# A two-layer decoder with a routed last stage: one ScalarE copy and two pairs of TensorE products put elsewhere in the order of the expert passage

### What is the reference?

```python
def _L1_ffn_ref(x, up, gate, down, router, w_up_s, w_gate_s, w_down_s):
    b, t, c = x.shape
    x_ = x.reshape(b * t, c)
    logits = x_ @ router.T
    idx = jnp.argmax(logits, axis=-1)
    onehot = jax.nn.one_hot(idx, router.shape[0], dtype=x.dtype)
    u = jnp.einsum('bc,ehc->ebh', x_, up)
    g = jnp.einsum('bc,ehc->ebh', x_, gate)
    h = jax.nn.silu(g) * u
    ye = jnp.einsum('ebh,ech->ebc', h, down)
    y = jnp.einsum('ebc,be->bc', ye, onehot)
    ys = jax.nn.silu(x_ @ w_gate_s.T) * (x_ @ w_up_s.T) @ w_down_s.T
    return (y + ys).reshape(b, t, c)
...
x = _layernorm(x + _L1_ffn_ref(x, ...), axis=-1)
return x
```

### What was edited?

In ScalarE's program the first spare copy (`spare_ug(2)`, L1506) moves from ahead of the small copy AT16 (L1538) and of the gathered tokens' copy (`gathered(0, ...)`, L1510) to behind both; its expert's number is loaded earlier, between the two tanh of the shared expert (L1530). `spare_ug(4)` moves from ahead of the first hidden tanh (L1515) to behind the second gathered copy, and `spare_ug(6)` from ahead of the second hidden tanh to behind it. In TensorE's program the two calls of `residual5` (L1148) move from ahead of `shared_down` (L1135) to just behind the products that spread the ranks (L1185), ahead of `group_ug(0)` (L1104). The table HEAD_ACT follows the new order. The amount of work stays the same.

```diff
-HEAD_ACT = {name: n + 1 for n, name in enumerate(("sq", "yc", "ths0", "ths1", "ugx2", "at16", "xg0", "atr", "ugx4", "thm0", "xg1", "ugx6", "thm1", "hmT0",
+HEAD_ACT = {name: n + 1 for n, name in enumerate(("sq", "yc", "ths0", "ths1", "at16", "xg0", "ugx2", "atr", "thm0", "xg1", "ugx4", "thm1", "ugx6", "hmT0",
...
@@ TensorE
                 ins = mm(bank(AT_BANK, t * P, P), AT16[:, t:t + 1].to_broadcast([P, P]), ident16[:], start=True, stop=True)
             ins.then_inc(*head("at"))
+            residual5(0)
+            residual5(1)
             pe.wait_ge(sig["head_act"], HEAD_ACT["xg0"])
             group_ug(0)
             gather(1, ("far0", "far1"))
...
             group_down(0)
             group_down(1)
-            residual5(0)
-            residual5(1)
             shared_down()
             turn_hidden5(2)
             give_back(0)
@@ ScalarE
-            def spare_ug(n):
-
-                e = nc.scalar.value_load(EXPERT[0:1, n:n + 1], min_val=0, max_val=NE - 1)
+            def spare_expert(n):
+
+                return nc.scalar.value_load(EXPERT[0:1, n:n + 1], min_val=0, max_val=NE - 1)
+
+            def spare_ug(n, e=None):
+
+                e = spare_expert(n) if e is None else e
                 a = W_AT["ug"][0]
                 f(UGX[:, n, :], W[:, bass.ds(e * 512 + a, 512)], ACT.Copy).then_inc(*head(f"ugx{n}"))
...
             act.wait_ge(sig["head_pool"], HEAD_POOL["half"])
             shared_tanh(0)
+            act.wait_ge(sig["head_dve"], HEAD_DVE["expert"])
+            third = spare_expert(2)
             shared_tanh(1)
-            act.wait_ge(sig["head_dve"], HEAD_DVE["expert"])
-            spare_ug(2)
             act.wait_ge(sig["head_dve"], HEAD_DVE["at"])
             f(AT16[:], AT[:], ACT.Copy).then_inc(*head("at16"))
             gathered(0, 0, S)
+            spare_ug(2, third)
             act.wait_ge(sig["head_ps"], HEAD_PS["at"])
             f(ATR[:], bank(AT_BANK, 0, S), ACT.Copy).then_inc(*head("atr"))
-            spare_ug(4)
             hidden_tanh(0)
             gathered(1, S, PLACES)
+            spare_ug(4)
+            hidden_tanh(1)
             spare_ug(6)
-            hidden_tanh(1)
             hidden_copy(0)
             hidden_tanh(2)
```

### What does the profiler show before the change?

How to read it: one execution, slowest core, us unless ns; L and a number is a source line. 1 busy time by engine, 2 the same in 40 slices (tenths; PEclk the granted TensorE clock), 3 DMA queues, 4 the chain that set the end, 5 groups by cost and what they waited for, 6 DMA issues and landing times.

```text
span 185.4 us, 4373 instructions; the slowest of 8 cores (184.7 to 185.4 us)
## 1 busy us (share of the span) xinstructions
PE 164.4 (89%) x1629; PEld 104.4 (56%) x1629; DVE 138.7 (75%) x356; ACT 103.3 (56%) x235; POOL 92.8 (50%) x131
## 2 busy tenths in 40 slices
PE   6997969688999979999998778999999999999990
PEld 4476656454764657756877533444554566753580
DVE  7777574729779976897567886589899799859804
ACT  3167785342591473774733568889677663036720
POOL 8945744799523711000002527977877698038302
PEclk9999999999999999999999999999999999999997
DMA  4999999300000000000000000000000000000000
GB/s 84 223 223 269 339 352 340 132 5 0 4 4 0 0 0 5 0 0 4 0 4 4 0 0 0 5 0 0 0 5 0 0 0 4 0 0 2 4 0 28
DMA packets 2182, 9.45 MB, mean 51 GB/s; under 512 B 241, under 2 KB 1010, under 8 KB 1906
## 3 DMA queue, kind: packets, MB, share of 16 engines
q1 hardware_dynamic: 2018, 9.05, 16.9%
q10 hardware_dynamic: 144, 0.13, 0.4%
HBM read 9.05 MB, written 0.13 MB: 50 GB/s over the span
## 4 chain that ended last, share of the span: by engine, by line
PE 65%; DVE 20%; ACT 8%; issue 3%; POOL 2%; POOLq 0%; ACTq 0%; DVEq 0%
PE PS L980 8%; PE PS L563 4%; DVE NMW L2263 3%; PE PS L523 3%; PE PS L970 3%; PE PS L478 3%; PE PS L995 2%; PE PS L971 2%; DVE NMP L1854 2%; PE PS L572 2%; PE PS L1104 2%; PE PS L494 2%; PE PS L467 2%; PE PS L952 2%; PE PS L527 2%
## 5 line engine op out<-in xcount | busy, mean ns | idle before, releaser
L2263 DVE TENSOR_REDUCE NMW<-PS 128x1 f16<-128x512 f32 x32 | 20.7, 687 | 6.4 <-PE PS L952 5.8
L1233 ACT ACTIVATE AREA<-PS,LN_LIFT 128x512 f32<-128x512 f32 (+1 forms) x24 | 14.6, 634 | 18.1 <-PE PS L527 10.9
L1734 POOL TENSOR_TENSOR VP<-VP,AREA 128x512 f32<-128x512 f32 x16 | 20.4, 1277 | 6.7 <-ACT AREA L1462 6.1
L1462 ACT ACTIVATE AREA<-PS,LN_LIFT 128x512 f32<-128x512 f32 x32 | 20.3, 686 | 4.2 <-PE PS L971 3.9
L1854 DVE TENSOR_REDUCE NMP<-PS 128x4 f16<-128x512 f32 (+2 forms) x24 | 14.4, 626 | 4.7 <-PE PS L495 4.6
L1590 POOL TENSOR_TENSOR SM<-SM,powm 128x1 f32<-128x1 f32 (+1 forms) x11 | 6.6, 601 | 20.9 <-DVE SM L1795 20.8
L1589 POOL TENSOR_TENSOR SM<-SM,powm 128x1 f32<-128x1 f32 x2 | 1.1, 549 | 30.4 <-DVE SM L1795 30.4
L980 PE MATMUL PS<-AREA,VX 128*64 128x256 f32 x128 | 15.5, 385 | 0.0
L1730 POOL TENSOR_TENSOR VP<-AREA 128x512 f32<-128x512 f32 x8 | 10.1, 1266 | 6.7 <-ACT AREA L1462 6.6
L563 PE MATMUL PS<-AREA,VP 128*32 128x128 f32 (+1 forms) x288 | 12.4, 269 | 0.8 <-POOL AREA L1597 0.8
L970 PE MATMUL PS<-AREA,KHL 128*128 128x512 f16 x32 | 12.2, 383 | 0.9 <-ACT AREA L1455 0.9
(11 more groups left out here) (382 smaller groups left out, 436.3 us busy)
## 6 DMA issues: line engine op xcount, KB each, us to landing
W<-in_w SPq DMA_DIRECT2D x1, 3460.0 KB, 28.0
W<-in_w SPq DMA_DIRECT2D x1, 1888.0 KB, 18.5
AREA<-in_convrows SPq DMA_DIRECT2D x1, 768.0 KB, 12.8
AREA<-in_w SPq DMA_DIRECT2D x1, 512.0 KB, 7.6
R<-in_rows SPq DMA_DIRECT2D x1, 512.0 KB, 9.8
W<-in_w SPq DMA_DIRECT2D x1, 416.0 KB, 13.1
W<-in_w SPq DMA_DIRECT2D x1, 283.0 KB, 28.5
W<-in_w SPq DMA_DIRECT2D x1, 259.0 KB, 6.3
```

The source lines that it names most:

```text
L1233: f(PN[:, n % RING, 0:HG * nq], bank(4 + n % 2, 0, HG * nq), func, scale=scale, bias=bias).then_inc(*did("p"))
L1462: f(PX[:, c % 2, kt, :], bank(3 + (NK * c + kt) % 2), ACT.Exp, scale=float(XD) ** -0.5, bias=LN_LIFT[:]).then_inc(*did("px"))
L1734: g_.tensor_tensor(XS[:, c % 2], XS[:, c % 2], PX[:, c % 2, kt], ALU.add).then_inc(*did("xadd" if kt == NK - 1 else None))
L2263: v.tensor_reduce(NMW[:, c, m:m + 1], bank(1 + n % 2 if n else 3), AX.X, ALU.max, negate=True).then_inc(*did("xmax"))
```

### How fast was the old version?

| | before |
|---|---|
| median of 3 runs | 187.2 us (187.06 to 187.88) |
| profiled execution | 187.18 us |
| its span on the slowest core | 185.4 us (cores: 184.7 to 185.4) |
| PE busy | 164.4 us (89%) |
| DVE busy | 138.7 us (75%) |
| ACT busy | 103.3 us (56%) |
| POOL busy | 92.8 us (50%) |
| chain that ended last | PE 65%, DVE 20%, ACT 8%, issue 3%, POOL 2% |

### What was expected?

TensorE was taken to bound the kernel; 0.64 us falling away later, less 0.05 to 0.2 us lost at the first expert product, gave 0.45 to 0.6 us gained: 186.7 us, 0.5 under 187.2, range 186.2 to 187.4.

### What happened to the run time?

The edit hardly moved the run time (-0.33%).

| | before | after |
|---|---|---|
| median | 187.23 us (187.06 to 187.89, 22 runs) | 186.53 us (186.38 to 187.72, 22 runs) |
| ratio to before | | 0.9967, 95% interval 0.9956 to 0.9978 |
| profiled execution | 187.18 us | 187.21 us |
| its span on the slowest core | 185.4 us | 185.5 us |
| PE busy | 164.4 us (89%) | 165.6 us (89%) |

The account below looks back on a forecast made before the run.

Parts of the forecast that it names:

- The limit: From the rank-spreading products' start at 168.48 us, TensorE bounds the kernel, the chain of waits staying there for almost the whole passage.
- the worth of a product in it: Residual products moved out of their old, later place on TensorE: the 0.64 us they held there fall away.
- Start of the first expert product: Behind the moved residual products: start at 168.8 to 168.95 us against 168.76 before, 0.05 to 0.2 us lost.
- Its two terms: Ahead of the first expert product: rank products from 168.03 to 168.31 us, then residual products at their old 0.64 us.
- What falls away later: At the residual products' old place on TensorE: the 0.64 us that they held there.
- The danger on ScalarE: Spare copy and register load, some 0.9 us, push the second group's hidden-value copy to end near 175.2; needed about 175.35.

### Why was the prediction right, and which of its terms were off?

The main cause of the measured gain: TensorE had an idle piece of 0.45 us ahead of the rank-spreading products, because ScalarE did a spare weight copy of 0.63 us before the small copy that TensorE waited for. The timeline of before, core 4:

```profile
167.05 0.63 ACT L1506 ACTIVATE AREA<-W 128x512 f32 x1 [0.38 <-DVE AT L2380]
...
167.83 0.29 PE L1185 MATMUL PS<-ident,AT 128*128 128x128 f16 x2 [0.45 <-ACT AT L1538]
```

With that spare copy put behind, the rank-spreading products follow the gather at once. What is left is a shorter wait for the copy of the gathered tokens (0.36 us with ScalarE's new order alone), and the two residual products fill it. From the base product to the last instruction, on cores at or near the full clock, the kernel before takes 17.44 us; with ScalarE's new order alone 17.19 us; with the residual products moved alone 17.44 us; with both 16.82 us. So 0.25 us come from the order on ScalarE, nothing from the move of the residual by itself, and 0.37 us from the move once ScalarE is early. That is 0.62 us in all; the measured times are 187.23 and 186.53 us, ratio 0.9967 (0.9956 to 0.9978).

- **The limit was named rightly, the worth of a product in it was not.** The forecast said that TensorE bounds the passage behind the rank products, and held that a product moved away from there saves its full length on the chain. The first holds, the second does not (0.45 us for 0.64, below). In the trace after, nothing but TensorE stands in the chain from the base product to the final statistics, except 0.14 us of issue (time in which the profile shows no wait).
- **Start of the first expert product: wrong sign.** The forecast had it 0.05 to 0.2 us later than before; it came 0.12 us earlier (3.08 against 3.20 us behind the base product). Its two terms were too long for their new place. The rank products were put at 0.28 us, their duration before, when they followed an idle TensorE; running right behind the gather they hold the chain for 0.11 us. The residual products were put at 0.64 us; behind other products of the full 128x128 array they hold it for 0.50 us. These two terms make the forecast's 0.2 us; its lower value, 0.05 us, stands there without a sum. The Trainium skill, page "TensorE: Matmul & The Clock Gate", section "Architectural detail: the array is 16× 32×32, not 1× 128×128", says that TensorE can pull weight loads ahead of matmuls in flight. The trace after fits it: the residual's weight loads begin at 167.27 us, ahead of the rank products' modelled end at 167.49.
- **What falls away later: 0.45 us, not 0.64.** In the old place the weight load of the residual stood 0.20 us idle behind the down products, which use 32 columns of the array at a time. That time belongs to the place, not to the product: with the residual gone, the shared down product stands there and takes 1.09 us instead of 0.89.

The timeline of before, then of after, core 4, at that place:

```profile
175.08 0.52 PEld L1148 LDWEIGHTS PS<-Y,DIAG 128*128 128x128 f32 x4 [0.20 <-issue]
```

```profile
174.90 0.97 PEld L1135 LDWEIGHTS PS<-W,AREA 128*128 128x128 f32 x8 [0.20 <-ACT AREA L1530]
```

The releasers that the profile names for the idle time (in brackets) differ, but the 0.20 us is the same, also in the kernel in which only the residual moved. The Trainium skill, page "TensorEngine Tiling (Array Packing)", section "Key Properties", states that changing the tiling mode drains TensorE. The trace agrees in place and kind; that the drain is the whole of the 0.20 us was not measured apart. Where the products of after go the other way, from 128 columns to 32 (residual, then first expert products), no such idle time shows.

- **The errors nearly cancel, in part by luck.** Forecast: 0.64 less 0.05 to 0.2, that is 0.45 to 0.6 us, given as 0.5. Measured: 0.12 + 0.05 + 0.45 = 0.62 us. The residual's length was taken too long twice, by 0.14 us as a cost and by 0.19 us as a gain, and that mostly cancels by itself. The rank products were taken too long by 0.17 us as a cost alone; that the total still fell near the forecast is luck.
- **The danger on ScalarE did not come near.** The forecast let the copy of the second group's hidden values end 0.55 us later than before, just in time for its down product. It ended 0.19 us earlier (173.79 against 173.98 us on core 4). Its down products are the second half of the 0.88 us that begin at 174.09, so by estimate they start near 174.5, some 0.7 us later. Before, ScalarE had waited for TensorE just ahead of that copy, on core 4:

```profile
172.55 0.39 ACT L1515 ACTIVATE AREA<-PS 128x256 f32<-128x256 f32 x1 [0.56 <-PE PS L1104]
...
173.10 0.60 ACT L1550 ACTIVATE AREA<-PS 128x512 f32<-128x512 f32 x1 [0.17 <-PE PS L1142]
...
173.60 0.38 ACT L1520 ACTIVATE AREA<-PS 128x256 f32<-128x256 f32 x1
```

In the kernel after, these two waits, 0.56 and 0.17 us, are gone: the copies moved back took their place. They were in the trace of before and were left out of the estimate.

- **The other parts of the change carry nothing.** The change moves three spare copies on ScalarE and a register load, and of these only the first copy counts. With the register load put back right ahead of its copy the kernel took 186.48 us, and with the second and third spare copies back ahead of the tanh 186.52 us; the last instruction, counted from the base product, did not move (16.82 us in all three).

### What carries over to other kernels?

A short idle piece of the bounding engine has two uses that belong together: first let the other engine do what is waited for ahead of what is not, then fill what is left of the wait with work that has its inputs already. Done alone, the fill only moves cost from one place to another. When a product is moved, price it by its neighbours: here the 0.20 us that it cost behind products in another tile shape stayed with the place, and the next product paid it.

### What did the runs show of the hardware that was not expected?

- The load of an expert's number into a register of ScalarE took 0.48 us the first time in the passage and 0.28 to 0.29 us afterwards, with 0.15 to 0.17 us of register operations behind it. Where the copy ahead of it in the program had itself waited for TensorE, the load began only as that copy did, and the engine then stood idle ahead of the spare copy: 0.28 and 0.29 us with a later load (before, core 4), 0.47 us with the first one (the load put back right ahead of its copy). Where the copy ahead was queued behind other work, the load ran beside that work, from 167.6 us, and cost nothing (only the first spare copy moved: the next spare copy followed 0.12 us ahead of the recorded end of the copy in front of it, which had started at 168.23 us). So what decides is whether the engine has queued work while the load runs.
- The same four residual matmuls held the chain for 0.64 us behind 32-column products and for 0.50 us behind 128-column ones, and leaving them out of the first of these places saved 0.44 us: neither duration was the saving.
